# Sorting the edges of a graph by compare-exchange in place of counting and scattering, and attention targets by scans

### What is the reference?

```python
def gat(x, src, dst, W, att_src, att_dst, bias):        # twice: 4 heads of 64, then 8 heads of 32
    loops = arange(N); src, dst = [src, loops], [dst, loops]   # every node's own loop is added
    h = (x @ W).reshape(N, H, D)
    a_src, a_dst = (h * att_src).sum(-1), (h * att_dst).sum(-1)
    e = leaky_relu(a_src[src] + a_dst[dst], 0.2)
    e = exp(e - segment_max(e, dst)[dst])
    alpha = e / segment_sum(e, dst)[dst]
    return segment_sum(alpha[:, :, None] * h[src], dst).reshape(N, 256) + bias
x = x + gat(norm(x), ...)                  # layer 0
x = x + experts8(norm(x))                  # 8 experts of three linear maps, weights by one softmax
x = x + norm_affine(gat(norm(x), ...))     # layer 1
x = x + top2_of_4(norm(x))                 # a GAT over 131,072 other edges ("router") scores 4 experts
```

### What was edited?

The graph's and the router's edges are no longer placed by counts. `sort_keys` packs each edge into one 32-bit word (destination above source, a bit for real edges), laid out 128 x 1024 words for the router and 128 x 2048 for the graph, and sorts the words as fp32 numbers. VectorE does an exchange with one minimum and one maximum over half of the columns each, from one key buffer into the other. First each partition's row is sorted. Then, for j = 1 to 7, TensorE turns all keys so that partitions become columns ("across"), j exchanges run there, TensorE turns them back ("home"), and 10 (router) or 11 (graph) exchanges run again. VectorE and ScalarE each copy half of the PSUM banks back. Odd partitions hold negated keys, so that directions don't need other code. All exchanges are written out, none is in a loop. The router has 153 exchanges of 512 words, the graph 36 over 896 words a partition and 135 over 1024 words; the router's keys fill 2 banks each way, the graph's 4.

`count_edges` keeps the router's histogram, which its own part needs for the starts. The graph has none. `store_pairs` unpacks and stores the router's pairs. The graph's list now has 12,544 own loops in it. `edge_layout` stores the sorted keys, finds where the blocks start with two lookups, and gathers each tile with its neighbours as a window of 130 words: 15 indirect DMAs of GpSimd. A tile is a slice of the sorted list, its foreign edges masked, and there are 1856 tiles, that is 58 turns of 32, in place of 1760.

In a layer `edge_targets` is gone. The table row holds h, a_src and a_dst, a slot is DIM + 2H words wide in both versions, but now all of it is gathered; the accumulator is H words narrower. a_dst comes to the edges by scans in `weigh`, from each node's own loop. `finish_attention` divides the sum and adds the bias, without `hr`. `mix_experts` loses the router's scatters. The other stages are the same.

```diff
-def sort_edges(nc, K, name, src, dst, cols, padded, start, count, pairs, blk=None, placed=None):
...
-                    for u in range(HALF):
-                        dve.wait_ge(s["run_ready"], n * HALF + u + 1)
-                        o = run[h][:, u + 1, :] if u + 1 < HALF else run[1 - h][:, 0, :]
-                        nc.vector.tensor_tensor(o, run[h][:, u, :], quad(addp[u // 4])[:, u % 4, :], ALU.add)\
-                          .then_inc(s["run_ready"], 1)
-                    dve.wait_ge(s["same_ready"], n + 1)
...
-                with loop(pool, 0, N // 2) as i:
-                    for h in range(2):
-                        pool.wait_ge(s["scatter_ready"], i * 2 + h + 1)
-                        pool.sem_inc(s["passed"], 1)
-                        for u in range(HALF):
-                            nc.gpsimd.indirect_dma_start(
-                                pairs, bass.IndirectOffsetOnAxis(ap=placei[:, h, u:u + 1], axis=0),
-                                pair[:, h, u, :], None, bounds_check=NPOS, oob_is_err=False)\
-                              .then_inc(landed[h], 16)
...
+def sort_keys(nc, K, name, src, dst, keys, tag, own):
...
+                def exchange(view):
+                    nonlocal now, n
+                    if n:
+                        dve.wait_ge(stepped, 2 * n)
+                    low, high = view(keys[now])
+                    to_low, to_high = view(keys[1 - now])
+                    tt(to_low, low, high, ALU.min).then_inc(stepped, 1)
+                    tt(to_high, low, high, ALU.max).then_inc(stepped, 1)
+                    now, n = 1 - now, n + 1
...
+                        link(ts(dsti[0:r, a:b], dsti[0:r, a:b], shift, tag, ALU.logical_shift_left, ALU.bitwise_or))
+                        link(tt(bits(keys[0])[0:r, a:b], dsti[0:r, a:b], srci[0:r, a:b], ALU.bitwise_or))
...
+                for l in range(1, LB + 1):
+                    width = min(M, live(max(256, 1 << l)))
+                    exchange(mirrored(width, 1 << l))
+                    for k in range(l - 2, -1, -1):
+                        exchange(apart(width, 1 << k))
+                own_moves = 0
+                for j in range(1, PB + 1):
+                    for q in range(MINE):
+                        dve.wait_ge(turned, (j - 1) * 2 * Q + q + 1)
+                        (keep, turn), (o_keep, o_turn) = flips(j, across[q][:, :, :]), flips(
+                            j, columns(keys[1 - now], q))
+                        nc.vector.tensor_copy(o_keep, keep).then_inc(moved, 1)
+                        ts(o_turn, turn, -1.0, None, ALU.mult).then_inc(moved, 1)
+                        own_moves += 2
+                    now = 1 - now
...
+                    for k in range(j - 1, -1, -1):
+                        exchange(apart(M, 1 << k))
+                    for q in range(MINE):
+                        dve.wait_ge(turned, (j - 1) * 2 * Q + Q + q + 1)
+                        nc.vector.tensor_copy(columns(keys[1 - now], q), home[q][:, :, :]).then_inc(moved, 1)
+                        own_moves += 1
+                    now = 1 - now
+                    dve.wait_ge(moved, own_moves)
+                    dve.wait_ge(moved_act, j * 2 * (Q - MINE))
+                    for k in range(LB - 1, -1, -1):
+                        exchange(apart(M, 1 << k))
...
+                for j in range(1, PB + 1):
+                    for there, at, banks in ((0, place_of(LB, j), across), (j, (place_of(LB, j) + 1 + j) % 2, home)):
+                        pe.wait_ge(stepped, 2 * (ahead(j) + there))
+                        for q in range(Q):
+                            for h in range(4):
+                                mm = nc.tensor.transpose(banks[q][:, h, :],
+                                                         keys[at][:, (4 * q + h) * P:(4 * q + h + 1) * P],
+                                                         K["ident"][:, :])
+                            mm.then_inc(turned, 1)
...
+def store_pairs(nc, name, keys, pairs):
...
-def edge_layout(nc, K, name, cols, pairs, start, count, starti, has, lay):
...
+def edge_layout(nc, K, name, keys, cols, sorted_keys, lay):
...
+                for k in range(KB):
+                    nc.gpsimd.indirect_dma_start(win[:, k, :], None, words,
+                                                 bass.IndirectOffsetOnAxis(ap=posi[:, k:k + 1], axis=0))\
+                      .then_inc(win_in, 16)
...
-def edge_targets(nc, K, name, cols, H, starti, adn, fill, lay, out):
...
-                        slot[a][:, u, 0:DIM + H], None, htab,
+                        slot[a][:, u, :], None, table,
...
-                    act.wait_ge(scored, k + 1)
-                    nc.scalar.activation(slot[a][:, :, WC], slot[a][:, :, WC], ACT.Exp).then_inc(exp_ready, 1)
-                    act.wait_ge(fix_scored, k + 1)
-                    nc.scalar.activation(fix[0:1, 0:H], fix[0:1, 0:H], ACT.Exp).then_inc(fix_exp, 1)
+                    act.wait_ge(d_turned, k + 1)
+                    nc.scalar.activation(slot[a][:, :, WC], backp[:, 0:G * P].rearrange("p (h t) -> p t h", t=T),
+                                         ACT.Exp).then_inc(exp_ready, 1)
+                    act.wait_ge(f_turned, k + 1)
+                    nc.scalar.activation(fix[0:1, :], firstp[0:1, 0:G * P].rearrange("p (h t) -> p h t", t=T)[:, :, 0],
+                                         ACT.Exp).then_inc(fix_exp, 1)
...
                 def turn_back(k):
-                    pe.wait_ge(weighed, k * STEPS + 9)
+                    pe.wait_ge(weighed, k * STEPS + 17)
                     for g in range(G):
-                        mm = nc.tensor.transpose(cinp[0:1, g * P:(g + 1) * P], cinf[:, g, T - 1:T], K["ident"][:, :])
-                    mm.then_inc(cin_turned, 1)
+                        mm = nc.tensor.transpose(backp[:, g * P:(g + 1) * P], low[:, g, :], K["ident"][:, :])
+                    mm.then_inc(d_turned, 1)
+                    pe.wait_ge(weighed, k * STEPS + 19)
                     for g in range(G):
-                        mm = nc.tensor.transpose(maxp[:, g * P:(g + 1) * P], bwd[:, g, :], K["ident"][:, :])
-                    mm.then_inc(m_turned, 1)
+                        mm = nc.tensor.transpose(firstp[0:1, g * P:(g + 1) * P], fixc[:, g:g + 1], K["ident"][:, :])
+                    mm.then_inc(f_turned, 1)
 
...
-                        if u == HEAD + 11:
+                        if u == HEAD + 15:
                             turn_back(k)
...
+                        ts(innt[:, :], cont[a][:, 0, :], 0.0, None, ALU.is_equal).then_inc(weighed, 1)
+                        ts(inn[:, :], fm[a][:, :], 0.0, None, ALU.is_equal).then_inc(weighed, 1)
...
+                            m = stt(out=fill[:, g, :], in0=fm[a][:, :], scalar=0.0, in1=inp[:, (G + g) * P:(G + g + 1) * P],
+                                    op0=ALU.is_lt, op1=ALU.mult)
...
+                            m = scan(ad[:, g, :], inn[:, :], fill[:, g, :], cin[:, 1, g, T - 1:T], ALU.mult, ALU.add)
...
+                    elif s == 17:
                         dve.wait_ge(fix_exp, k + 1)
+                        ts(fix[0:1, :], fix[0:1, :], -1.0, None, ALU.add).then_inc(fix_ready, 1)
...
-                    nc.vector.tensor_tensor(heads(sums[h][:, :, :]), heads(acc[:, bass.ds(n * 2, 2), 0:DIM]),
-                                            wide(0, n * 2), ALU.mult)
-                    link(nc.vector.tensor_tensor(heads(t[h][:, :, :]), heads(hr[s][:, :, :]), wide(1, n * 2),
-                                                 ALU.mult))
-                    link(nc.vector.tensor_tensor(t[h][:, :, :], t[h][:, :, :], sums[h][:, :, :], ALU.add))
+                    link(nc.vector.tensor_tensor(heads(t[h][:, :, :]), heads(acc[:, bass.ds(n * 2, 2), 0:DIM]),
+                                                 wide(n * 2), ALU.mult))
...
-                    for u in range(n):
-                        nc.gpsimd.indirect_dma_start(
-                            pairs, bass.IndirectOffsetOnAxis(ap=place[:, u:u + 1], axis=0), pair[:, u, :], None,
-                            bounds_check=last, oob_is_err=False).then_inc(scattered, 16)
```

1050 lines of the change are left out of this document (437 added, 613 removed).

### What did one profiled run look like?

The page is one execution under the profiler, slowest core; times in us unless marked ns, Lnnn a source line. Parts: engine busy times, 40 slices in busy tenths (PEclk is TensorE's granted clock), DMA queues, the critical chain, the costliest instruction groups (busy, mean ns, idle before and its releaser), DMA issues. The chain is left out here.

```text
span 15955.7 us, 187896 instructions
## 1 busy us (share of the span) xinstructions
PE 9839.7 (62%) x40917; PEld 6696.0 (42%) x40917; DVE 8819.8 (55%) x22080; ACT 3890.8 (24%) x7905; POOL 8050.4 (50%) x8209
## 2 busy tenths in 40 slices
PE   3776466666444666661999997256666606999500
PEld 3665355555422333331555554123333304666300
DVE  8888966666555666665222224467777684111145
ACT  0221011111112333430333332033333312222100
POOL 0000077777536777771444443367777604777232
PEclk9665566666666777775999998577777756999755
DMA  1000000000023444454000001144444432222115
GB/s 37 0 0 10 0 1 1 1 1 1 30 73 100 110 110 110 110 105 118 12 14 12 14 12 47 70 121 112 112 112 111 98 96 78 50 50 49 32 39 195
DMA packets 708588, 938.42 MB, mean 59 GB/s; under 512 B 309013, under 2 KB 558461, under 8 KB 705950
## 3 DMA queue, kind: packets, MB, share of 16 engines
q0 software_dynamic: 333200, 567.48, 14.7%
q1 hardware_dynamic: 375054, 368.04, 7.2%
HBM read 750.91 MB, written 196.87 MB: 59 GB/s over the span
## 5 line engine op out<-in xcount | busy, mean ns | idle before, releaser
L434 POOL DMA_INDIRECT pairs<-sgs_pair,sgs_placei x1664 | 1781.3, 1070 | 999.8 <-issue 524.2
L1049 POOL DMA_INDIRECT g1sm_slot<-htab,g1sm_src x1760 | 1739.4, 988 | 715.3 <-issue 496.3
L1049 POOL DMA_INDIRECT g0sm_slot<-htab,g0sm_src x1760 | 1740.7, 989 | 617.9 <-issue 506.5
L1148 PE MATMUL g1sm_sump<-g1sm_slot,g1sm_to 128*128 128x272 f32 x3520 | 1488.5, 555 | 727.2 <-DVE g1ac_acc L1289 716.9
L1148 PE MATMUL g0sm_sump<-g0sm_slot,g0sm_to 128*128 128x264 f32 x3520 | 1401.4, 542 | 536.9 <-DVE g0ac_acc L1289 517.8
L407 PE MATMUL sgs_placep<-sgs_run,sgs_loT 128*128 128x98 f32 x3328 | 965.7, 434 | 848.8 <-DVE sgs_prod L331 846.6
L1148 PEld LDWEIGHTS g1sm_sump<-g1sm_slot,g1sm_to 128*128 128x128 f32 x3520 | 768.6, 254 | 1387.5 <-DVE g1sm_slot L1275 674.7
L1148 PEld LDWEIGHTS g0sm_sump<-g0sm_slot,g0sm_to 128*128 128x128 f32 x3520 | 796.4, 257 | 1087.7 <-issue 632.8
L1798 POOL DMA_INDIRECT rpairs<-f_pair,f_place x1024 | 1003.2, 980 | 481.7 <-issue 399.0
L407 PEld LDWEIGHTS sgs_placep<-sgs_run,sgs_loT 128*128 128x128 f32 x3328 | 844.3, 312 | 902.5 <-DVE sgs_prod L331 877.5
L496 POOL DMA_INDIRECT f_rows<-rtab,f_idxs x1024 | 968.7, 946 | 402.9 <-issue 321.8
(11 more groups left out here) (575 smaller groups left out, 20645.2 us busy)
## 6 DMA issues: line engine op xcount, KB each, us to landing
z<-f_zs SPq DMA_DIRECT2D x100, 512.0 KB, 3.0
gs_zs<-z SPq DMA_DIRECT2D x49, 1024.0 KB, 5.5
g0sm_slot<-htab,g0sm_src POOLq DMA_INDIRECT x1760
g1sm_slot<-htab,g1sm_src POOLq DMA_INDIRECT x1760
pairs<-sgs_pair,sgs_placei POOLq DMA_INDIRECT x1664, 2.1
f_x<-x SPq DMA_DIRECT2D x50, 512.0 KB, 3.9
rpairs<-f_pair,f_place POOLq DMA_INDIRECT x1024
f_rows<-rtab,f_idxs POOLq DMA_INDIRECT x1024, 2.4
```

Source lines behind the costliest of these rows:

```text
L434: nc.gpsimd.indirect_dma_start(pairs, bass.IndirectOffsetOnAxis(ap=placei[:, h, u:u + 1], axis=0), pair[:, h, u, :], None, bounds_check=NP ...
L1049: nc.gpsimd.indirect_dma_start(slot[a][:, u, 0:DIM + H], None, htab, bass.IndirectOffsetOnAxis(ap=src[a][:, u:u + 1], axis=0)).then_inc(la ...
L1148: nc.tensor.matmul(sump[u % BANKS][:, 0:W], to[u // LOT % RING][:, u % LOT, :], slot[a][:, u, :], start=True, stop=True).then_inc(summed, 1)
```

### How fast was the old version?

| what | value |
| --- | --- |
| median of three executions | 15967.91 us (15962.89 to 15976.0) |
| the profiled execution, its own time | 15957.27 us |
| its span | 15955.7 us |
| busy: TensorE / VectorE / ScalarE / GpSimd | 9839.7 / 8819.8 / 3890.8 / 8050.4 us |
| L434, the graph's scatters | 1781.3 us in 1664 instructions of GpSimd |
| L1049, gathers of a layer | 1740.7 and 1739.4 us in 1760 each |
| L1798, the router's scatters | 1003.2 us in 1024 |

### What was predicted before the run?

No engine bounds the whole; GpSimd bounds layer 0's aggregation, VectorE with its issuing layer 1's. Terms -3183 - 518 + 129 + 172 - 22 - 78 = -3500 from 15957.3 give 12457, plus 10.6: 12470, range 12370 to 12720.

### What happened to the run time?

Run time went down by 22.6%.

The changed kernel takes 12365.96 us (median of 4, 12359.58 to 12371.5) beside 15970.62 us of the kernel before (15962.89 to 15976.0). The ratio is 0.774, 95% interval 0.773 to 0.776. The direction and nearly the whole size came as forecast, 12470; the time lies 104 us under that and 4 us under the range, so the range did not hold it.

The account below looks back on a forecast made before the run.

Parts of the forecast that it names:

- Front, -3183: Everything ahead of layer 0, sorting and layout: 1168 us in place of 4351, bounds -60 to +130.
- Strides at 0: Exchanges at distance one, whose operands and result step by two words, were taken to cost nothing extra.
- the row on the cast: Profile row: a cast reading every second of 1792 words took 1.09 us, so two words' distance cost nothing.
- The row at four words: Profile row: an operation reading and writing at four words' distance took 1.88 ns a word.
- edge_targets and layer 0's aggregation: Both edge_targets stages go, -518 us; layer 0's aggregation has three more turns, at 41.9 us a turn, +129.
- Layer 1's aggregation, +172: VectorE's turn in layer 1 becomes 43.2 us, bounds 42 to 46, with three more turns: +172 us.
- Waits can't vanish and one is new: 1.65: In layer 1's turn, VectorE's waits stay and the last step newly waits for ScalarE's second exp: 1.65 us.
- finish_attention, -22 and -78: Last stage of each layer: layer 0, set by GpSimd's stores, -22 us; layer 1, bound by VectorE, -78.
- At nothing: Table stages and the eight experts were priced at no change; the experts' gain at most 30 us.
- Strides at 61: Rival: exchanges at two words' distance cost what the four-word row shows, +61 us, 12531 in all; chance .12.
- VectorE bounding both layers at 43.5 and 46: Rival: VectorE sets both aggregations, with turns of 43.5 and 46 us, +251, 12721 in all; chance .17.
- Gaps in code that runs once: Rival: 648 written-out exchange instructions each pay a .5 us fetch gap, +324, 12794 in all; chance .03.
- Slower: Rival: gathering and weighing follow each other in the aggregations, 84 us a turn, +4736, 17206 in all; chance .01.

Follow-up runs that it names:

- before_24: The kernel before, with only 24 of a turn's 32 tiles gathered in both aggregations from the third turn on: 15774.45 us.
- turn_27: The changed kernel with the turn back ahead of tile 27's product, its old place, in place of tile 31's: 12396.98 us.
- strides: The changed kernel with 46 VectorE minimum operations ahead of the sort, on words at distances of 1, 2, 3, 4 or 8: 12437.94 us.
- shift_18: The changed kernel with 18 single-word VectorE writes ahead of layer 1's aggregation: 12408.63 us.
- fa_filler: The changed kernel with two VectorE operations of 512 words put back into each step of layer 0's last stage: 12412.41 us.

### Why was the prediction right, and where not?

**The bound now.** "VectorE, with its issuing, bounds layer 1" was right: before_24 took a quarter of GpSimd's gathers away, and the turn in the middle of the stage stayed (41.98 and 41.97 us). "GpSimd bounds layer 0" was right.

**Front, -3183.** It was -3218. Exchanges came to the hundredth of a microsecond, the turns .4 us cheaper each, the store 9 for 14, and the layout 80 for 92, inside its 70 to 120.

**Strides at 0.** Right: all 49 exchanges at distance one ran at the full rate, and the row on the cast was the one to go by. The row at four words is right too, for four words.

**edge_targets and layer 0's aggregation.** Right, the second to the microsecond.

**Layer 1's aggregation, +172.** It was +103, the largest miss. The step that failed is "Waits can't vanish and one is new: 1.65". Waits did vanish: those for TensorE's carries and maxima, 2.1 us a turn, went whole with the steps that took them, and the new wait, for exp, added .3. Waits fell by 1.8 us where 1.35 had been forecast. The work came to +1.8 and not +2.15, and .3 of other idle time went that had been held constant. Together VectorE's turn became .4 us shorter where +.8 was forecast. Left at its old place the turn back would have cost .4 us of this again (turn_27). I also never asked what GpSimd's floor in layer 1 was: the 40.9 us that I worked out for it left out the gaps that carry TensorE's name, and with them it is 41.6, level with what VectorE's turn became.

**finish_attention, -22 and -78.** Layer 1 was right. In layer 0 the sign was wrong. I had seen that stores set the step, but 3.63 us was the distance of one pair of stores; the 49 stores of before were (7458.4 - 7268.5) / 48 = 3.96 us apart in the mean. Then I carried it over as it was; but a store's landing goes by what is issued with it, and the change moved exactly that. The steps became 32 us longer, and the part ahead of them, where the own loops' weights were, some 10 shorter.

**At nothing.** The experts were, as said. The table stages gave 9 us each, a small copy less in each of 50 steps, costed at nothing without an upper end.

**The sum and its range.** 12457 for the profiled execution, 12368.35 measured: +44 of layer 0's finish, -18 of the tables, -69 of layer 1, -35 of the front, and -11 of the experts, the rest and layer 1's finish. Then I added the 10.6 us by which the profiled execution of before stood under its median; the changed one's stood 2.4 above. That correction had nothing behind it, and without it the lower end, 12359, would have held the time. The lower end counted only two of the bounds, and the stages at nothing had none.

**Rivals.** Strides at 61: no, every exchange ran at full rate. VectorE bounding both layers at 43.5 and 46: no; the row of the first message waiting for exp is 59.9 us in 43 times, 1.4 a turn and under the 2 that would have been its sign, and 1.0 of it is idle time that was there before. Gaps in code that runs once: none. Slower: no.

### What carries over to other kernels?

Where an engine issues transfers, list its gaps and look at the longest, not at who is named: equal gaps are its own pace, and that pace is the floor to compute before pricing another engine's added work. A gap can change its name and not its length, as the 1.0 us before the first message did, so compare gaps by where they stand. And read a loop's turn from its middle, since the ends of a stage can hide what a bound does. Where a stage waits for a store just issued, keep two in flight before tuning anything else in it. And price a removed wait or operation by what is then released together, since it can put a load and a store into each other's way.

### What did the runs show of the hardware that was not expected?

- A store of 256 KB landed in 2.9 us with a load of the same size issued .5 us before it, in 3.6 together with it, in 3.9 with the load .2 behind it and in 4.05 with the load .3 behind.
- The jump back of VectorE's loop of some 560 instructions cost .75, 1.1, 1.7 or 2.7 us in the mean (changed kernel, strides, shift_18, fa_filler), with the loop the same and only instructions added ahead of it. The last three fetch 6 packets of instructions in a pass of the loop, the first 5. In a stage near VectorE's bound that is up to 67 us of the kernel.
- VectorE takes every second word at the full rate, also as a result; every third costs 1.3 ns and every fourth or eighth 1.8, and spreading operands and result together costs no more than either.
